# Two projection matmuls of attention moved behind the last values, in place of four dummy matmuls

**Profile.** One profiled execution on the slowest core, in us unless ns is written; L12 is line 12 of the kernel. 1 busy time (PEld: TensorE's weight loads), 2 busy tenths in 40 slices (PEclk: granted clock), 3 DMA queues, 4 the chain that ended last, 5 costly groups with the idle time before them and its releaser, 6 DMA issues.

```text
span 205.6 us, 3780 instructions; the slowest of 8 cores (204.6 to 205.6 us)
## 1 busy us (share of the span) xinstructions
PE 191.4 (93%) x1379; PEld 135.8 (66%) x1379; DVE 153.8 (75%) x366; ACT 118.0 (57%) x198; POOL 74.0 (36%) x112
## 2 busy tenths in 40 slices
PE   8997889799999999999997997989999999999994
PEld 2456678578999699699683745435455455555992
DVE  4989998856888568979897899899999959115121
ACT  7055964348618748734985676245575778856120
POOL 5128101568997757416824644006000000001000
PEclk9999999999999999999999999999999999999999
DMA  4999997100000000064028046860000000000001
GB/s 86 280 312 301 278 316 192 39 0 0 2 5 0 0 3 0 0 116 91 0 42 163 5 80 124 237 187 0 1 3 0 0 3 1 3 0 2 3 0 51
DMA packets 19586, 15.04 MB, mean 73 GB/s; under 512 B 13488, under 2 KB 17008, under 8 KB 19568
## 3 DMA queue, kind: packets, MB, share of 16 engines
q1 hardware_dynamic: 19568, 14.80, 28.2%
HBM read 11.38 MB, written 0.26 MB: 57 GB/s over the span
## 4 chain that ended last, share of the span: by engine, by line
PE 50%; DVE 29%; POOL 6%; ACT 6%; issue 6%; DMA 1%; SPq 0%; DVEq 0%; ACTq 0%; POOLq 0%
PE P L1718 7%; DVE pmax L1253 7%; PE P L2026 6%; PE P L2013 5%; PE P L1971 4%; PE P L1800 4%; PE P L1813 3%; PE P L1785 3%; PE P L1772 3%; PE P L2159 2%; POOL nrm L606 2%; PE P L1708 2%; PE P L1830 2%; DVE s_buf L1166 2%; DVE bn L842 1%
## 5 line engine op out<-in xcount | busy, mean ns | idle before, releaser
L1253 DVE TENSOR_REDUCE pmax<-P 128x1 f32<-128x512 f32 x64 | 40.3, 681 | 3.4 <-PE P L1971 3.2
L1670 ACT ACTIVATE s_buf<-P 128x1024 f32<-128x1024 f32 x32 | 31.0, 1021 | 13.6 <-PE P L2013 13.6
L1718 PE MATMUL P<-zeros_bf 128*128 128x512 bf16 x94 | 26.4, 416 | 1.3 <-DVE zeros_bf L934 1.0
L1971 PE MATMUL P<-work,q_st 96*128 96x512 bf16 x64 | 20.5, 382 | 2.9 <-DVE pmax L1253 1.2
L1813 PE MATMUL P<-w_hi,h_hi 128*128 128x256 f32 x64 | 19.2, 300 | 0.0
L1481 ACT ACTIVATE s_buf<-P,small 128x256 f32<-128x256 f32 x32 | 13.4, 469 | 9.5 <-PE P L1785 5.2
L1718 PEld LDWEIGHTS P<-zeros_bf 128*128 128x128 bf16 x94 | 9.6, 106 | 12.9 <-issue 4.2
L1813 PE MATMUL P<-w_hi,h_lo 128*128 128x256 f32 x64 | 18.1, 283 | 0.0
L1813 PE MATMUL P<-w_lo,h_hi 128*128 128x256 f32 x64 | 18.1, 283 | 0.0
L2026 PE MATMUL P<-s_buf,v_all 128*32 128x256 f32 x256 | 17.1, 385 | 0.2 <-ACT s_buf L1670 0.2
L1489 ACT ACTIVATE h_hi<-s_buf 128x512 fp32r<-128x512 f32 x16 | 9.8, 628 | 12.5 <-PE P L1813 12.3
(11 more groups left out here) (260 smaller groups left out, 428.9 us busy)
## 6 DMA issues: line engine op xcount, KB each, us to landing
v_all<-in_L_cond_W SPq DMA_DIRECT2D x2, 1024.0 KB, 17.5
work<-in_L_cond_adaln_w SPq DMA_DIRECT2D x1, 1536.0 KB, 23.6
s_buf<-in_L_cond_w_w SPq DMA_DIRECT2D x2, 640.0 KB, 7.3
work<-in_L_cond_Wm SPq DMA_DIRECT2D x1, 768.0 KB, 10.2
w_qkv<-in_L_cond_qkv_w SPq DMA_DIRECT2D x1, 768.0 KB, 14.7
s_buf<-in_L_cond_w_w SPq DMA_DIRECT2D x1, 704.0 KB, 4.1
x_tok<-in_x SPq DMA_DIRECT2D x2, 256.0 KB, 5.6
work<-in_L_cond_Wm SPq DMA_DIRECT2D x1, 512.0 KB, 5.7
```

The lines of the kernel that those rows point to most:

```text
L1253: v.tensor_reduce(out=pmax[:, m, hd, t, half:half + 1], in_=bank, axis=AX.X, op=ALU.max).then_inc(bank_used, 1)
L1670: a.activation(probs[:, b % PROBS, :], (P01, P23)[b % 2][:, :], ACT.Exp).then_inc(p_ready, 1)
L1718: mm(bank, zeros_bf[:, :], zeros_bf[:, :].unsqueeze(1).to_broadcast([P, BANK // P, P]), start=True, stop=True)
L1971: return mm(bank, q_st[0:SP_ROWS, h, t * P:(t + 1) * P], k_st[0:SP_ROWS, h, half * BANK:(half + 1) * BANK], start=True, stop=True)
```

**Timings so far.**

| what | before |
|---|---|
| time, median of 3 runs | 207.31 us (207.29 to 207.39) |
| time of the profiled execution | 207.38 us |
| its span on the slowest core (all cores 204.6 to 205.6) | 205.6 us |
| PE busy | 191.4 us, 93% |
| DVE busy | 153.8 us, 75% |
| ACT busy | 118.0 us, 57% |
| POOL busy | 74.0 us, 36% |
| granted TensorE clock, mean of a core | 0.998 to 1.000 |
| PE's share of the chain that ended last | 50% |

**Reference program.**

```python
def _L0_cond_ref(...):   # layer norm, S5 scan, feed-forward with gelu; gives x
...
def _L1_cond_ref(x, c, pos, adaln_w, adaln_b, qkv_w, lnq_w, lnk_w, proj_w, proj_b, w1_w, w3_w, w2_w):
    # x_mod, q, k, v by 16 heads of 16; q and k normed and rotated
    scores = jnp.einsum('bhqd,bhkd->bhqk', q, k) / jnp.sqrt(jnp.float32(Dh))
    attn = jax.nn.softmax(scores, axis=-1)
    attn_out = jnp.einsum('bhqk,bhkd->bhqd', attn, v)
    attn_out = attn_out.transpose(0, 2, 1, 3).reshape(B, T, D)      # T 1024, D 256
    x = x + gate_msa[:, None, :] * (attn_out @ proj_w + proj_b)
    h = _rms(x) * (1.0 + scale_mlp[:, None, :]) + shift_mlp[:, None, :]
    mlp = jax.nn.silu(h @ w1_w) * (h @ w3_w) @ w2_w
    return x + gate_mlp[:, None, :] * mlp
```

**Change tried.**

`project(j, 0)`, the product of the first 128 attention columns with the projection's weights for query tile j, is no longer issued behind blocks 24 and 29 (one for each j) in the last quad. `project(0, 0)` now stands directly behind the last values, where two dummies stood, and `project(1, 0)` behind the second transposes of the tail, where two dummies stood as well. So for j = 1 the product of `x_own` with the identity is now the first of its bank and carries `start`. The arithmetic stays, but for the order of that sum. Nothing changes on the other engines.

```diff
-WARM_TAIL = (2, 3, 2, 10, 4)
+WARM_TAIL = (10, 4)
...
-PROJ_AT = (24, 29)
...
             def project(j, k):
 
-                return mm(proj_bank(j), u_k[0][:, k, j * P:(j + 1) * P], w_proj[:, k, :], start=(k == 0), stop=(k == KD - 1), skip_group_check=True)
+                return mm(proj_bank(j), u_k[0][:, k, j * P:(j + 1) * P], w_proj[:, k, :], start=(k == 0 and j == 0), stop=(k == KD - 1), skip_group_check=True)
...
                     stream(behind)
-                    for j in range(OT):
-                        if PROJ_AT[j] // PAIR == b // PAIR:
-                            pe.wait_ge(w_gated, 2)
-                            pe.wait_ge(bank_used, STREAM_AT["part", 0] + 1)
-                            if j == 1:
-                                pe.wait_ge(bank_used, STREAM_AT["out", NQ - 2] + 1)
-                            project(j, 0)
             for b in range(BLOCKS * NQ - PV_LAG, BLOCKS * NQ):
                 p_v(b)
-            keep_warm(WARM_TAIL[0], BU_BANK)
+            pe.wait_ge(w_gated, 2)
             pe.wait_ge(bank_used, STREAM_LAST)
+            project(0, 0)
             for j in range(OT):
                 pe.wait_ge(pv_copied, NQ + j)
                 nc.tensor.transpose(last_out_bank(j), pv_sb[:, j * P:(j + 1) * P], ident[:, :]).then_inc(out_last, 1)
             pe.wait_ge(own_biased, 1)
             for j in range(OT):
-                mm(proj_bank(j), ident[:, :], x_own[:, j, :], start=False, stop=False, skip_group_check=True)
+                mm(proj_bank(j), ident[:, :], x_own[:, j, :], start=(j == 1), stop=False, skip_group_check=True)
...
                 nc.tensor.transpose(last_part_bank(j), attn[:, j, (KD - 1) * P:KD * P], ident[:, :]).then_inc(part_last, 1)
-            keep_warm(WARM_TAIL[2], BU_BANK)
+            project(1, 0)
             for j in range(OT):
                 pe.wait_ge(u_ready, KD * GR["att", 0] + j + 1)
                 project(j, KD - 1).then_inc(own_out_ready, 1)
-            keep_warm(WARM_TAIL[3], BU_BANK)
+            keep_warm(WARM_TAIL[0], BU_BANK)
...
-            keep_warm(WARM_TAIL[4], FF_OUT)
+            keep_warm(WARM_TAIL[1], FF_OUT)
```

**Forecast.** The prediction took TensorE to set the pace in the last quad, with ScalarE close behind. About 1.0 us gained in the loop, less 0.1 us lost in the tail, gave 206.4 us, with a range of 206.1 to 206.9 us.

**Effect.** The kernel needs nearly the same time, 0.4% less.

The changed kernel takes 206.38 us (median of 10 executions), the kernel before 207.24 us (10 executions, 207.13 to 207.39). The ratio is 0.996, with a 95% interval of 0.9951 to 0.997: 0.86 us, or 0.4%, faster, and clear of the noise. As a time, the interval stands for a gain of 0.6 to 1.0 us.

What follows compares the result with a forecast made beforehand.

Steps and rivals of the forecast that it cites:

- TensorE sets the pace in the last quad, ScalarE is close behind: Last quad of attention: ScalarE idles 0.38, 0.30 and 0.57 us before its last three pairs of exponentials, waiting for scores.
- The loop gives 0.95 to 1.05 us of the 1.06 us: Last quad: two projections of 0.53 us leave TensorE's chain; ScalarE's 1.25 us of idle time lets 0.95 to 1.05 be gained.
- The tail grows by 0.1 us, as two projections take 1.06 us and four dummies 0.97: Tail: projections of 1.06 us replace dummies of 0.97 us on the chain, so it grows by about 0.1 us.
- The sum: Whole kernel: -1.0 us in the loop plus 0.1 us in the tail gives -0.9 us, thus 206.4 us.
- The clock as the way to a slower end: Short waits in the last quad lower TensorE's clock; first gates and values run at half speed: about 209.4 us; slower 0.04.
- What could eat into it: Last quad: the pair after ScalarE's copy starts some tenths late; tail: a projection loads wider weights than a dummy.

**Why the prediction was right.**

The main cause of the measured 0.86 us is that two projection products of 0.53 us each left TensorE's in-order queue in the last quad of attention, where TensorE set the pace, for waits in the tail that held nothing but dummies. With both products left out of the kernel altogether, the stretch from the exponentials of block 24, in the last quad, to the copy of `x_own` in the tail took the same 12.03 to 12.04 us as with both in the tail, against 12.95 before on the even cores and 12.86 on the odd ones: in the tail they are free.

- **TensorE sets the pace in the last quad, ScalarE is close behind.** Right. ScalarE stood idle for 0.38, 0.30 and 0.57 us before its last three pairs of exponentials, each time for scores. After the change it is 0, 0.40 and 0.04, and TensorE waits for ScalarE instead (0.24 and 0.33 us).
- **The loop gives 0.95 to 1.05 us of the 1.06 us.** The mechanism was right, the term was sized too high: it measured 0.92 us on four cores and 0.83 on the other four. The forecast added the three idle times to 1.25 us and held that against 1.06. They cannot be pooled: the 0.30 us stand where no product left, and they became 0.40. With the product of block 24 moved alone the stretch was 0.39 us (0.30) shorter; with that of block 29 moved alone it was 0.52 to 0.53 us shorter, the full size. The shortfall is all at the first place, and it is a wait of TensorE's own: the scores of block 27 use the PSUM bank of block 25 and now had to wait for its exponentials, so that on TensorE the scores of the pair took 1.11 us on core 4 and 1.19 on core 5, instead of 0.97. That is 0.14 and 0.22 us of the 0.53. At the second place TensorE waits as well, but there ScalarE goes through with 0.04 us of idle time and sets the end.
- **The tail grows by 0.1 us, as two projections take 1.06 us and four dummies 0.97.** This term measured 0.00: the tail is 3.66 to 3.67 us on every core with dummies, with projections and with neither. It was counted as TensorE's work in a row, though the sentence beside it had it that the dummies fill waits. Without dummies TensorE stood idle there for 0.49 and 0.24 us, for ScalarE's copies. Behind it everything moved as a block, as was forecast: from the copy of `x_own` to the end pass 20.1 to 20.4 us before and 20.0 to 20.4 after.
- **The sum.** The two misses have opposite signs: 0.83 to 0.92 minus 0.00, against 1.0 minus 0.1. So the forecast of 206.4 us agrees with 206.38 partly because they cancel; in the second digit it was luck, and what the traces bear out is the direction and the place of the gain.
- **The clock as the way to a slower end.** It did not come about: each core's mean granted clock in the profiled execution is 0.998 to 1.000, thus at the upper level, 2.4 GHz, and with the four dummies taken out and nothing put in their place it was 1.000 on every core of the profiled execution.
- **What could eat into it: the pair behind ScalarE's copy of the third quad's values starts late, and a projection's weights load longer than a dummy's.** A part was lost in the loop, but not in this way. The pair starts 0.26 us after the start of the copy, with no idle time, and ScalarE then stands idle for 0.40 us before the next pair, so what the copy costs is not on the way to the end. The loss is the wait for the exponentials of block 25, which stand in front of the copy. The weights cost nothing: the tail kept its length. No run moved the copy or gave the scores another bank; this is read from the timelines.

The Trainium skill, "Perfetto Trace Analysis", section "Optimization Strategy", says that a kernel can have regimes in which the most contended engine changes. This trace agrees, within a few microseconds of the changed kernel: before the pair of block 28 ScalarE stood idle for 0.40 us for TensorE, before the pair of block 30 for 0.04.

**What to carry to other kernels.**

Fillers on the chain that ended last can mark a wait of about their size: the chain gives the four dummies 0.97 us here, taking them out gave nothing, and real work of their length was free in their place. So look for work in an in-order queue that is ready early, sits where that engine sets the pace and is needed only behind such a wait. Count the gain place by place, not by the sum of the follower's idle times: at each place ask how long the follower stood idle, and what the first engine itself will wait for when it comes earlier (here a bank that an exponential still reads); and count work put into a wait by what sticks out of it: here one projection of 0.53 us fits in each, and 0.43 us of dummies more behind each cost 0.75 us of the 0.86.

**What the runs showed of the hardware that was not expected.**

The cores are not alike in the size of the gain. Before the change, the even cores needed 12.95 us for the stretch from block 24 and the odd ones 12.86; the pair of exponentials that begins it had come after 0.17 us of idle time on core 4 and 0.26 on core 1, behind the transfer of the last shift rows. In the changed kernel TensorE waits for the exponentials of block 25 on every core, and from there on all eight go alike: they take 12.03 us, so that the even cores gained 0.92 us and the odd ones 0.83. The median over executions, 0.86 us, lies between the two, but its interval of 0.6 to 1.0 us would hold either.
